# Recurrent unit's output in two steps behind the tanh, at twice the value, and first-layer rows scaled ahead of a wait

### What is the reference?

```python
x = _layernorm(x + _L0_gnn_ref(x, adj, ...))     # two-layer network on (1+eps) x + adj x
x = _layernorm(x + _L1_gnn_ref(x, ...))
x = _layernorm(x + _L2_gnn_ref(x, adj, ...))     # graph attention
x = _layernorm(x + _L3_gnn_ref(x, adj, ...))     # graph attention

def _layernorm(x, axis=-1, eps=1e-05):
    ...
    return (x - m) / jnp.sqrt(v + eps)

def _L1_gnn_ref(x, ...):
    ...                                          # x_conv: two convolutions; A = exp(-dist); x_nmp = A @ msg
    r = sigmoid(gi_r + gh_r)
    z = sigmoid(gi_z + gh_z)
    nn_ = tanh(gi_n + r * gh_n)
    return (1.0 - z) * nn_ + z * x
```

### What was edited?

With x the layer's input, n the tanh and tz = 2z - 1, v, the unit's output plus x, was built as 0.5 (tz + 1)(x - n) + (x + n) in four steps behind the tanh; now 2v = (tz + 3) x - (tz - 1) n is built, with the first product taken ahead of the tanh. The norm behind it takes four times epsilon. The scaling of the next batch's first-layer rows (`finish_x1`) is issued ahead of VectorE's wait for `s_xc`, and no longer behind the instruction that waits.

```diff
-def norm_stats(eng, st, src, t):
+def norm_stats(eng, st, src, t, eps):
...
-    st.did(eng.tensor_scalar(t.v[:, :], t.mv[:, :, 1], LN_EPS, None, ALU.add))
+    st.did(eng.tensor_scalar(t.v[:, :], t.mv[:, :, 1], eps, None, ALU.add))
...
-                norm_stats(dve, Steps(dve, s_st[2], b, STAT_STEPS), tok(bank[5]), nb)
+                norm_stats(dve, Steps(dve, s_st[2], b, STAT_STEPS), tok(bank[5]), nb, 4 * LN_EPS)
...
+                if not last:
+                    finish_x1(t + 1)
                 dve.wait_ge(s_xc, 2 * (t + 1))
                 if not first:
                     dve.wait_ge(s_gate, GATES * t)
                 dve.tensor_tensor(xcp[1][:], xcT[:], xcp[0][:].bitcast(F32), ALU.subtract).then_inc(s_xcl, 1)
-                if not last:
-                    finish_x1(t + 1)
                 dve.wait_ge(s_xn, t + 1)
                 dve.tensor_tensor(xnp_[1][:], bank[2][:], xnp_[0][:].bitcast(F32), ALU.subtract).then_inc(s_xnl, 1)
-                st = Steps(dve, s_gru, t, 6)
+                st = Steps(dve, s_gru, t, GRU_STEPS)
...
+                dve.wait_ge(s_tz, t + 1)
+                st.did(dve.scalar_tensor_tensor(out=ghT[:], in0=tzT[:], scalar=3.0, in1=x1T[:, p, :],
+                                                op0=ALU.add, op1=ALU.mult))
                 dve.wait_ge(s_n, t + 1)
-
-                st.did(dve.tensor_tensor(ghT[:], x1T[:, p, :], nT[:], ALU.subtract))
+                st.did(dve.scalar_tensor_tensor(out=nT[:], in0=tzT[:], scalar=-1.0, in1=nT[:],
+                                                op0=ALU.add, op1=ALU.mult))
                 st.wait()
-                dve.wait_ge(s_tz, t + 1)
-                st.did(dve.scalar_tensor_tensor(out=ghT[:], in0=tzT[:], scalar=1.0, in1=ghT[:],
-                                                op0=ALU.add, op1=ALU.mult))
-                st.did(dve.tensor_tensor(nT[:], x1T[:, p, :], nT[:], ALU.add))
-                st.wait()
-                if not first:
-                    dve.wait_ge(s_tv, t)
-                st.did(dve.scalar_tensor_tensor(out=vT[:], in0=ghT[:], scalar=0.5, in1=nT[:],
-                                                op0=ALU.mult, op1=ALU.add))
+                st.did(dve.tensor_tensor(vT[:], ghT[:], nT[:], ALU.subtract))
                 st.end()
```

More of the change, by code:

```diff
@@ L367, in build @@
         GATES = 4
+        GRU_STEPS = 5
         S_STEPS = 12
@@ L796, in x1_t @@
                 if old:
-                    act.wait_ge(s_gru, 6 * (b - 1))
+                    act.wait_ge(s_gru, GRU_STEPS * (b - 1))
                 act.copy(x1p[p][0][:], bank[3][:]).then_inc(s_x1T, 1)
@@ L860, in iteration @@
                 act.activation(tzT[:], bank[5][:], ACT.Tanh, bias=half_b[:, 1:2], scale=0.5).then_inc(s_tz, 1)
-                act.wait_ge(s_gru, 6 * t + 2)
+                act.wait_ge(s_gru, GRU_STEPS * t + 2)
                 act.activation(nT[:], nT[:], ACT.Tanh,
@@ L1076, in make_x1 @@
                 dve.wait_ge(s_ysb, b + 1)
-                norm_stats(dve, Steps(dve, s_st[1], b, STAT_STEPS), yk, na)
+                norm_stats(dve, Steps(dve, s_st[1], b, STAT_STEPS), yk, na, LN_EPS)
             def finish_x1(b):
@@ L1575, in turn_v @@
             def turn_v(b):
-                pe.wait_ge(s_gru, 6 * (b + 1))
+                pe.wait_ge(s_gru, GRU_STEPS * (b + 1))
                 turn4(bank[5], vT).then_inc(s_tv, 1)
```

### What did one profiled run look like?

The page is one execution under the profiler, slowest core; times in us unless marked ns, Lnnn a source line. Parts: engine busy times, 40 slices in busy tenths (PEclk is TensorE's granted clock), DMA queues, the critical chain, the costliest instruction groups (busy, mean ns, idle before and its releaser), DMA issues.

```text
span 857.5 us, 15736 instructions
## 1 busy us (share of the span) xinstructions
PE 802.0 (94%) x4673; PEld 637.3 (74%) x4673; DVE 654.0 (76%) x1885; ACT 480.5 (56%) x935; POOL 418.9 (49%) x451
## 2 busy tenths in 40 slices
PE   9899999999999999999999998868899999999995
PEld 7678778778788788788787687757877777676663
DVE  5768768768768768768668667599689999668896
ACT  1344454454444444443454454289799999278883
POOL 0454444444345335336335345100777777159996
PEclk9999999999999999999999999955999999999998
DMA  7021121121120220220220200084024324144432
GB/s 248 24 73 54 47 98 50 48 98 37 61 98 26 72 98 19 79 98 12 86 98 9 89 24 15 26 285 157 25 75 110 98 86 147 62 124 135 127 96 62
DMA packets 50865, 70.18 MB, mean 82 GB/s; under 512 B 3793, under 2 KB 22033, under 8 KB 50705
## 3 DMA queue, kind: packets, MB, share of 16 engines
q1 hardware_dynamic: 50400, 69.65, 24.9%
q10 hardware_dynamic: 432, 0.15, 0.1%
HBM read 52.98 MB, written 16.81 MB: 81 GB/s over the span
## 4 chain that ended last, share of the span: by engine, by line
PE 63%; DVE 15%; ACT 9%; issue 8%; POOL 3%; DMA 1%; DVEq 0%; SPq 0%; POOLq 0%; ACTq 0%
PE bank L1517 17%; PE bank L1521 9%; PE bank L1522 8%; PE bank L1523 8%; PE wide L1517 7%; PE bank L1744 3%; ACT zT L899 2%; ACT AT L899 2%; DVE nT L1224 2%; PE bank L1527 2%; PE bank L1757 2%; PE wide L1757 1%; ACT nT L862 1%; DVE ghT L1219 1%; DVE nT L1211 1%
## 5 line engine op out<-in xcount | busy, mean ns | idle before, releaser
L1521 PE MATMUL bank<-c_hi,conv_hi 128*128 128x256 f32 x416 | 124.0, 298 | 0.0
L1522 PE MATMUL bank<-c_lo,conv_hi 128*128 128x256 f32 x416 | 118.0, 284 | 0.0
L1523 PE MATMUL bank<-c_hi,conv_lo 128*128 128x256 f32 x416 | 117.7, 283 | 0.0
L679 POOL TENSOR_TENSOR AT_lo<-AT,AT_hi 128x512 fp32r<-128x512 f32 x64 | 82.0, 1304 | 72.5 <-ACT AT_hi L803 72.5
L1521 PEld LDWEIGHTS bank<-c_hi,conv_hi 128*128 128x128 f32 x416 | 79.1, 190 | 9.4 <-issue 5.9
L1522 PEld LDWEIGHTS bank<-c_lo,conv_hi 128*128 128x128 f32 x416 | 79.0, 190 | 0.7
L1523 PEld LDWEIGHTS bank<-c_hi,conv_lo 128*128 128x128 f32 x416 | 79.2, 190 | 0.0
L727 POOL TENSOR_SCALAR zT<-AT,c,d 128x512 f32<-128x512 f32 x64 | 56.4, 885 | 29.9 <-PE bank L1744 19.6
L718 POOL TENSOR_TENSOR AT<-AT,hidT 128x512 f32<-128x512 f32 x32 | 40.7, 1273 | 48.7 <-ACT hidT L891 48.7
L662 POOL TENSOR_TENSOR x_lo<-x1T,x_hi 128x512 fp32r<-128x512 f32 x16 | 22.0, 1378 | 84.5 <-ACT x1T L799 84.5
L1517 PE MATMUL bank<-adj,xk 128*128 (+1 forms) x128 | 58.6, 598 | 0.1
(11 more groups left out here) (314 smaller groups left out, 2347.0 us busy)
## 6 DMA issues: line engine op xcount, KB each, us to landing
adj<-adj_t SPq DMA_DIRECT2D x23, 1024.0 KB, 7.2
xk<-x_tok SPq DMA_DIRECT2D x16, 256.0 KB, 2.9
xT<-x_fm SPq DMA_DIRECT2D x16, 256.0 KB, 3.0
x_dram<-c1w SPq DMA_DIRECT2D x16, 256.0 KB, 2.0
wh_dram<-whk SPq DMA_DIRECT2D x16, 256.0 KB, 2.1
ebc<-ei_dram SPq DMA_DIRECT2D x16, 256.0 KB, 3.3
whk<-wh_dram SPq DMA_DIRECT2D x16, 256.0 KB, 2.6
hp_dram<-nT SPq DMA_DIRECT2D x16, 256.0 KB, 2.1
```

The lines of the kernel that those rows point to most:

```text
L679: pool.tensor_tensor(ATp[1][:, c, :], AT[:, c, :], ATp[0][:, c, :].bitcast(F32), ALU.subtract).then_inc(s_al, 1)
L1521: pe.matmul(out_, w[0], x[0], start=start, stop=False)
L1522: pe.matmul(out_, w[0], x[1], start=False, stop=False)
L1523: return pe.matmul(out_, w[1], x[0], start=False, stop=stop)
```

### How fast was the old version?

| | |
|---|---|
| time, median of 3 runs | 859.87 us (859.06 to 861.19) |
| profiled execution | 859.27 us, span 857.5 us |
| TensorE busy | 802.0 us, 94% |
| VectorE busy | 654.0 us, 76% |
| ScalarE busy | 480.5 us, 56% |
| GpSimd busy | 418.9 us, 49% |
| chain that ended last | TensorE 63%, VectorE 15%, ScalarE 9%, issue 8% |

### Did it help?

Run time went down by 2.9%.

The changed kernel takes 834.49 us (834.16 to 834.83), the kernel before 859.63 us: 25.1 us less, a ratio of 0.9707, 95% interval 0.9692 to 0.9723. The prediction was 842.5 us with a range of 838 to 849, so the side is right and the size is too small.

The account below looks back on a forecast made before the run. TensorE was taken to set the time: 0.85 and 0.2 us a batch, 16 us over 15 batches, plus 1.4 us after the last, about 17.5 us off 859.87 us, gave 842.5 us, range 838 to 849.

Parts of the forecast that it names:

- the whole 0.85 us a batch: TensorE's wait before the transposes of F: the output, some 1.5 us sooner, covers all 0.85 us a batch.
- the 0.25 us before the turn of the output: TensorE's wait before the recurrent output's turn: only partly back, as the convolution waits for GpSimd's low part at 421.53 us.
- the last step would be slowed to 1.1 us beside GpSimd: VectorE's two steps left behind the tanh: one of about 0.7 us, one slowed to 1.1 us, ending near 419.3 us.
- not 1.5 us: Recurrent output on VectorE: the two steps left behind the tanh end some 1.5 us sooner than today's four.
- the rows scaled ahead of the wait save TensorE a wait: Row scaling, 1.11 us, moves into VectorE's idle time; the weight load's wait ends, 0.2 us a batch on TensorE.
- the last batch gives 1.4 us: After the last batch the chain is exposed: two steps fewer of 0.69 us give 1.4 us.
- The way to the slower side: GpSimd's root a microsecond later than the low part: gates wait 0.5 us a batch beyond the saving, near 867 us; slower 0.02.
- 1.05 us a batch: Loop gain on TensorE: 0.85 us before F and 0.2 us for the rows, 16 us over 15 batches.

### Why the side was right and the size was not

The main cause of the 25.1 us: in every batch the recurrent unit's output leaves VectorE about 2.06 us sooner (3.72 us after the unit's first step starts, against 5.78 us before the change). F, the small tile that VectorE builds next and TensorE transposes, is ready about 1.3 us sooner (7.26 us against 8.58 us). That shortens the three places at which TensorE, which sets the time, waited: before it transposes the output (the turn), before the convolution behind, and before it transposes F. With the two-step form alone, the rows' scaling left behind the wait, the kernel took 838.58 us, 20.8 us less than before.

In each trial that changed the unit's steps the time follows F. With the two-step form alone F is ready 7.25 us after the unit's first step, and 1.33 us a batch makes 20.0 us over 15 batches, against 20.8 us measured. With all four steps kept, but two of them reading one source from PSUM so that they no longer held up GpSimd's steps (its output is then no longer the unit's), F is ready after 7.70 us, 13.2 us sooner in all, and the kernel took 846.21 us, 13.0 us less. A VectorE step added behind the changed unit's output made it 7.85 us with two SBUF sources and 7.40 us with one from PSUM, 8.9 and 2.1 us later in all; the kernels took 9.0 and 2.6 us more.

So the change did not only remove two steps of 0.69 us: the steps that went were those that collided with GpSimd's, and ending the collisions alone brought more than half as much as the two-step form. How the 20.8 us divide in the changed kernel itself, between steps removed and collisions ended, isn't settled, as both come with the same edit. Against the four steps reading PSUM the two-step form has its output 1.33 us sooner still, but F only 0.45 us.

- That TensorE waits for F and that the sooner output ends this wait: right in kind, too large in size. The forecast was that the whole 0.85 us a batch would go. The stretch from the convolution's start to the transposes of F fell by 0.64 us, and 0.25 us of waiting are left, as TensorE now comes to F sooner too.
- That the 0.25 us before the turn of the output come back only in part, because the convolution behind it waits for GpSimd's low part (the low half of the convolution's input) "which the change leaves alone": **this step failed.** It was counted as nothing and measured 0.68 us a batch, 0.42 us up to the turn and 0.26 us between the turn and the convolution, some 10 us over 15 batches. The change does not leave GpSimd's steps alone: the second one, ahead of the low parts, fell from 1.07 to 0.64 us, and the first two low parts together from 1.92 to 1.45 us. As the convolution starts sooner, TensorE can use 1.3 us of F's coming sooner and not only the 0.85 us that it waited there. With one VectorE step of two SBUF sources added behind the output, GpSimd's second step was back at 1.07 us, the gap before the convolution back at 0.60 us, and the kernel at 843.50 us; with the same step reading one source from PSUM, GpSimd's step stayed at 0.62 us and the kernel at 837.07 us.
- That the last step would be slowed to 1.1 us beside GpSimd: wrong. It took 0.69 us; it now starts 0.08 us ahead of GpSimd's first step, and it is GpSimd's that takes longer, 1.09 us. The output came 2.06 us sooner, not 1.5 us. F gained only 1.3 us of these, because its own small steps then met GpSimd's low parts: a scaling of 128x24 took 0.59 us in place of 0.18 us, two copies of 128x4 0.82 in place of 0.24 us.
- That the rows scaled ahead of the wait save TensorE a wait: right, a little short. Forecast 0.2 us a batch; with the scaling moved and the four steps left as they were, the kernel took 854.61 us, 4.8 us less, 0.32 us in each of 15 batches.
- That the last batch gives 1.4 us, as the chain is exposed there: wrong, 0.4 us. In TensorE's order filler matmuls on `ones`, of whose result nothing is used, stand ahead of the turn. The timeline of the kernel after, at the end of the last batch:

```profile
518.63 4.26 PE L1513 MATMUL bank<-ones 128*128 128x128 f32 x36
...
521.03 0.69 DVE L1225 TENSOR_TENSOR ghT<-ghT,nT 128x512 f32<-128x512 f32 x1
...
522.73 0.60 PE L1523 MATMUL wide<-ident,ghT 128*128 128x128 f32 x4
```

And of the kernel before:

```profile
545.81 0.69 DVE L1224 TENSOR_TENSOR nT<-x1T,nT 128x512 f32<-128x512 f32 x1
...
547.27 0.66 PE L1527 MATMUL wide<-ident,ghT 128*128 128x128 f32 x4 [0.20 <-DVE ghT L1228]
```

After the change the output is ready at 521.72 us, but the matmuls on `ones` run until 522.89 us; before it TensorE waited only 0.20 us behind them. From the last `Rt`, VectorE's copy of the transposed F, to the norm's first statistics behind this turn the kernel gained only 0.44 us (25.60 us before, 25.16 us after). The first line is the step that took 1.12 us in the loop: here GpSimd is idle, and it takes 0.69 us.

- The way to the slower side, the convolution output's low part held up by GpSimd's root (the norm's inverse root, which the scaling of the rows needs): it did not come. VectorE scales the rows at once behind the step ahead of them and still waits 0.38 us for ScalarE afterwards (4.6 us in twelve batches).

In sum, 1.05 us a batch were forecast and about 1.6 us came, which over 15 batches is 24.1 in place of 16 us; the end of the loop gave 0.4 in place of 1.4 us. The wait for F and the loop's end came out smaller than forecast and hid a part of what the failed step left out.

On this exclusion the Trainium skill, page "SBUF — State Buffer", section "SBUF: two separate sides", states that VectorE and GpSimd share a port pair that is an exclusive lock: a GpSimd operation, and a VectorE operation with two SBUF inputs (only against a GpSimd operation that reads SBUF) or in a 2-port performance mode, hold it for the whole instruction, whichever starts first, and the other is fully blocked. For two inputs the traces agree: the added step took 1115 ns with two SBUF sources and 683 ns with one from PSUM, and GpSimd's neighbour 1069 and 621 ns. F's small copies read one source and were held up too, 462 against 158 ns; in which mode they ran, no run here shows.

### What carries over to other kernels?

A step of one engine that takes longer than its like elsewhere in the same trace (1.12 us where the same shape takes 0.69 us) is probably held up by another engine: find which, and count what that engine gains when the step goes. Where VectorE and GpSimd work side by side, a source left in PSUM can be worth much of what a removed step is: here 13.0 us for two steps that read PSUM, 20.8 us for the form with two steps fewer behind the tanh. Check a reading of a timeline on several batches: one batch of the changed kernel divides its gain differently from all the others. Before an exposed end is credited, look at what the bounding engine has in its order ahead of it.

### What did the runs show of the hardware that was not expected?

- Collisions between VectorE and GpSimd cost even the smallest steps: two copies of 128x4 took a mean of 462 ns each in the changed kernel, where GpSimd's low part ran beside them, and 158 ns in the kernel with the added PSUM step, where they came after it. They read one source each, so two SBUF sources are not the only condition; which one-source steps are held up, these runs don't settle.
- A step of 0.68 us added to the chain that bounds F cost only 2.6 us over 15 batches, 0.17 us each, as it moved those copies out of GpSimd's way.
- Who starts first matters: VectorE's last step took 0.69 us when it started 0.08 us ahead of GpSimd's step, and GpSimd's took 1.09 us; a step of the same size started inside GpSimd's took 1.12 us.
